# An adaptive-norm transformer block: the opening chain, the folding stages and the last pair of batches in a new order

**Trace summary.** How to read it: one execution, slowest core, us unless ns; L and a number is a source line. 1 busy time by engine, 2 the same in 40 slices (tenths; PEclk the granted TensorE clock), 3 DMA queues, 4 the chain that set the end, 5 groups by cost and what they waited for, 6 DMA issues and landing times.

```text
span 465.1 us, 7705 instructions
## 1 busy us (share of the span) xinstructions
PE 352.3 (76%) x2429; PEld 239.6 (52%) x2429; DVE 297.4 (64%) x642; ACT 299.1 (64%) x399; POOL 236.7 (51%) x634
## 2 busy tenths in 40 slices
PE   2866857887688879878986997798879778576453
PEld 2634635656465566646563746474556455335233
DVE  2332678667766777778876868676877675816442
ACT  4231343584669887878888878887987798454240
POOL 7242494357658653875487367537752622432120
PEclk9998578999899879988998889798978998979569
DMA  4402961098107643791649264727443780110000
GB/s 86 123 1 53 120 125 24 1 133 141 24 1 91 78 60 99 84 107 36 138 62 111 71 96 55 94 92 90 64 51 92 91 104 10 40 29 25 1 1 27
DMA packets 45008, 31.77 MB, mean 68 GB/s; under 512 B 11504, under 2 KB 43531, under 8 KB 44972
## 3 DMA queue, kind: packets, MB, share of 16 engines
q1 hardware_dynamic: 44972, 31.34, 43.9%
HBM read 10.29 MB, written 2.13 MB: 27 GB/s over the span
## 4 chain that ended last, share of the span: by engine, by line
PE 39%; POOL 19%; DVE 16%; ACT 12%; issue 10%; SPq 2%; DMA 1%; POOLq 0%; DVEq 0%; ACTq 0%
PE chainX L798 6%; PE score L873 5%; DVE prob L1469 3%; ACT sines L1089 3%; PE av L895 3%; PE chainP L782 3%; DVE prob L1465 3%; POOL var L1582 3%; PE av L813 2%; DVE stat L1259 2%; PE chainP L781 2%; ACT k_parts L1011 1%; SPq L411 1%; PE chainA L710 1%; POOL z L1592 1%
## 5 line engine op out<-in xcount | busy, mean ns | idle before, releaser
L1465 DVE SCALAR_TENSOR_TENSOR prob<-sines,score 128x1024 f32<-128x1024 f32 x64 | 77.3, 1217 | 31.8 <-ACT sines L1089 31.7
L1089 ACT ACTIVATE sines<-score 128x1024 f32<-128x1024 f32 x64 | 65.4, 1024 | 27.2 <-PE score L854 27.1
L1092 ACT ACTIVATE prob<-prob 128x1024 f32<-128x1024 f32 x64 | 66.6, 1049 | 21.8 <-DVE prob L1469 21.6
L1469 DVE SCALAR_TENSOR_TENSOR prob<-score,prob 128x1024 f32<-128x1024 f32 x64 | 75.5, 1214 | 7.1 <-PE score L873 6.8
L873 PE MATMUL score<-qs,ks 128*128 128x256 bf16 x256 | 45.2, 314 | 11.1 <-DVE prob L1469 5.6
L854 PE MATMUL score<-qf,kfpad 128*128 128x256 f16 x256 | 41.3, 289 | 13.4 <-DVE prob L1465 10.4
L873 PEld LDWEIGHTS score<-qs,ks 128*128 128x128 bf16 x256 | 25.7, 109 | 32.2 <-DVE prob L1465 11.3
L854 PEld LDWEIGHTS score<-qf,kfpad 128*128 128x128 f16 x256 | 25.4, 105 | 30.5 <-DVE prob L1465 17.3
L895 PE MATMUL av<-prob,v_T 128*32 128x256 f32 x512 | 34.4, 408 | 0.7 <-ACT wdn L1096 0.7
L1572 POOL TENSOR_TENSOR agg<-stat 128x4 f32<-128x4 f32 x21 | 4.3, 204 | 59.5 <-DVE stat L1259 59.5
L1005 ACT ACTIVATE q_parts<-chainA,cols 128x512 bf16<-128x512 f32 x24 | 16.3, 679 | 23.2 <-PE chainA L702 15.1
(11 more groups left out here) (322 smaller groups left out, 870.0 us busy)
## 6 DMA issues: line engine op xcount, KB each, us to landing
qs<-q_parts SPq DMA_DIRECT2D x64, 128.0 KB, 5.1
ks<-k_parts SPq DMA_DIRECT2D x64, 128.0 KB, 5.5
rows<-gate_rows SPq DMA_DIRECT2D x8, 512.0 KB, 3.9
x_a<-in_L_attn_x SPq DMA_DIRECT2D x8, 256.0 KB, 6.4
kfpad<-kf SPq DMA_DIRECT2D x32, 64.0 KB, 2.5
x_p<-in_L_attn_x SPq DMA_DIRECT2D x8, 256.0 KB, 6.1
out<-o_T SPq DMA_DIRECT2D x7, 256.0 KB, 2.4
prob<-in_L_wmod SPq DMA_DIRECT2D x1, 384.0 KB, 4.1
```

The costliest lines, as they stand in the source:

```text
L1089: fn(sines[:, m % 2, :], score[m % 2][:, :], ACT.Sin, scale=SIN_SCALE).then_inc(s["sin_done"], 1)
L1092: fn(prob[:, m, :], prob[:, m, :], ACT.Exp, scale=0.05).then_inc(s["exp_done"], 1)
L1465: v.scalar_tensor_tensor(prob[:, m, :], sines[:, m % 2, :], 10.0, score[m % 2][:, :], ALU.add, ALU.mult).then_inc(s["tile_read"], 1)
L1469: v.scalar_tensor_tensor(prob[:, m, :], score[m % 2][:, :], 2.5, prob[:, m, :], ALU.mult, ALU.add).then_inc(s["tile_read"], 1)
```

**Starting point.**

- time, median of 3 (range): 470.24 us (468.2 to 470.45)
- the profiled execution: 466.88 us, its span 465.1 us
- busy in the span: PE, DVE, ACT, POOL: 352.3, 297.4, 299.1, 236.7 us
- mean granted TensorE clock: 0.884 of full speed
- chain that ended last: PE, POOL, DVE, ACT, issue: 39%, 19%, 16%, 12%, 10%
- 0 to 14 us: PE, DVE, ACT, POOL busy: 5.11, 4.17, 6.13, 10.35 us
- 14 to 45 us: 21.27, 10.37, 7.59, 7.86 us
- 197 to 248 us: 42.83, 40.31, 42.59, 33.65 us
- 420 to 435 us: 8.42, 7.54, 8.61, 2.66 us
- 435 to 450 us: 7.29, 9.96, 2.32, 4.16 us

**Computes.**

```python
mod = (silu(c) @ wmod)                       # sa, ca, ga, sb, cb, gb per batch
h = layernorm(x) * (1 + ca) + sa
Q, K, V = h @ Wq + bq, h @ Wk + bk, h @ Wv + bv          # 8 heads of 16
qq, kq = Q @ Wc2q + bc2q, K @ Wc2q + bc2q                # 8 amplitudes per head
fid = (qq . kq) / max(|qq| * |kq|, 1e-8)
qw = fid * (1 + 0.1 * sin(pi * fid))
probs = softmax(0.5 * qw + 0.5 * (Q . K) / 4)
x1 = layernorm(h + (probs @ V) @ Wo + bo) * g1 + beta1
qm = (x1 @ W1 + b1) @ Wm + bm
qe = tanh(qm) * cos(qm * pi / 4)
x = x + ga * (layernorm(x1 + (qe @ Wqo + bqo) @ W2 + b2) * g2 + beta2)
h = layernorm(x) * (1 + cb) + sb
# 9 butterfly stages each on 512 features, up and down
x = x + gb * (W_con(butterfly_down(gelu(butterfly_up(h @ W_exp) + up_bias))) + biases)
```

**Modification.** The small vectors are loaded by ScalarE's queue instead of SyncE's, and Wv has a semaphore of its own. A_h comes before the weight transposes, and the products of first weights are in two groups. For pair 0, VectorE squares the amplitudes and makes the inverse norms (as GpSimd did), and the amplitudes' pieces come before the keys; A_k2, A_v, two of three folded products (p1, p2) and the butterfly columns follow cosine tile 0. w2 lies in g_F instead of sines. SETUP and FINAL are placed anew. In the last pair a dummy Silu precedes P_x1/0 on ScalarE and a dummy Gelu T_z/0, and both sines come before both tanhs. The diff, cut to its core:

```diff
+FIRST_ORDER = {
+    "pe": "modulation weights A_h shared biases A_qk A_q turns A_q1 A_q2 A_tk A_tq p0 A_k A_k1",
+    "act": "A_h A_q A_q1 A_q2 A_hk A_hq A_k A_k1",
+    "dve": "A_stats scalars A_qk A_n2 A_lk A_lq A_tk weights A_tq gates",
+    "pool": "A_stats A_norm zeros",
+}
...
-    "pe": ["A_q2+0 H0-1 H1-1 A_k+0 H2-1 A_k1+0 P_o0-1", "H3-1 A_k2+0 P_o1-1", "P_at-1 T_z-2", "P_u-1", "", "T_f0-2 A_v+0 T_f1-2", "T_f2-2", "P_x1-1 P_qm-1", "", "T_f3-2", "", "P_qe-1 P_y-1", "T_out-2", "H0+0", "H1+0", "", "T_z-1", "H2+0 T_f0-1 P_o0/0 H3+0 T_f1-1 T_f2-1 P_o1/1 P_at/0 T_f3-1 P_u/0 P_at/1 P_u/1 T_out-1 P_x1/0 P_x1/1 P_qm/0 P_qm/1 P_qe/0 P_qe/1 P_y/0 P_y/1 T_z/0 T_f0/0 T_f1/0 T_f2/0 T_z/1 T_f0/1 T_f3/0 T_f1/1 T_f2/1 T_f3/1 T_out/0 T_out/1"],
-    "act": ["A_k1+0 A_k2+0 E1-1", "P_at-1", "T_z-2", "A_hb+0", "", "T_f0-2 T_f1-2", "P_x1-1", "P_sin-1", "P_tanh-1 T_f2-2 P_qe-1 T_f3-2", "", "A_v+0", "", "", "", "", "", "", "E0+0 T_z-1 T_f0-1 E1+0 T_f1-1 T_f2-1 P_at/0 P_at/1 T_f3-1 P_x1/0 P_x1/1 P_sin/0 P_tanh/0 P_sin/1 P_tanh/1 P_qe/0 P_qe/1 T_z/0 T_f0/0 T_z/1 T_f1/0 T_f2/0 T_f0/1 T_f1/1 T_f2/1 T_f3/1 T_f3/0"],
-    "dve": ["P_o0-1 P_o1-1", "", "", "P_u-1", "", "P_x1-1", "P_qm-1", "", "", "", "P_y-1", "", "", "P_v-1 P_x2-1", "T_out-2", "", "P_o0/0", "P_o1/1 P_u/0 P_u/1 P_x1/0 P_x1/1 T_out-1 P_qm/0 P_rr/0 P_qm/1 P_rr/1 P_tanh/0 P_tanh/1 P_y/0 P_y/1 P_v/0 P_v/1 P_x2/0 P_z/0 P_x2/1 P_z/1 T_out/0 T_out/1"],
-    "pool": ["", "", "", "P_u-1", "", "", "", "P_rr-1", "", "", "", "P_tanh-1", "P_y-1", "P_x2-1", "T_out-2", "P_z-1", "", "P_o1/1 P_o0/0 P_u/0 P_u/1 T_out-1 P_y/0 P_y/1 P_x2/0 P_x2/1 P_z/0 P_z/1"],
+    "pe": ["A_q2+0 H0-1 A_k+0 H1-1 H2-1 P_o0-1 H3-1 P_o1-1", "A_k1+0 P_at-1", "P_u-1 A_k2+0", "T_z-2", "T_f0-2", "A_v+0 P_x1-1 P_qm-1", "", "P_qe-1", "T_f1-2 P_y-1", "T_f2-2", "", "T_f3-2", "", "T_out-2 H0+0", "H1+0", "", "", "P_o0/0 H2+0 T_z-1 P_at/0 H3+0 T_f0-1 P_o1/1 P_u/0 P_at/1 T_f1-1 P_u/1 T_f2-1 P_x1/0 P_x1/1 P_qm/0 P_qm/1 T_f3-1 P_qe/1 P_qe/0 P_y/0 P_y/1 T_out-1 T_z/0 T_f0/0 T_f1/0 T_f2/0 T_f3/0 T_z/1 T_f0/1 T_f1/1 T_f2/1 T_f3/1 T_out/0 T_out/1"],
+    "act": ["A_hb+0 E1-1", "P_at-1", "A_k1+0", "T_z-2 A_k2+0", "", "P_x1-1", "P_sin-1 P_tanh-1", "P_qe-1", "T_f0-2 T_f1-2 T_f2-2", "T_f3-2", "A_v+0", "", "", "E0+0", "", "", "", "T_z-1 P_at/0 E1+0 T_f0-1 P_at/1 T_f1-1 T_f2-1 P_x1/0 P_x1/1 P_sin/0 P_sin/1 P_tanh/1 P_tanh/0 P_qe/1 P_qe/0 T_f3-1 T_z/0 T_f0/0 T_z/1 T_f1/0 T_f2/0 T_f3/0 T_f0/1 T_f1/1 T_f2/1 T_f3/1"],
+    "dve": ["P_o0-1 P_o1-1", "P_u-1", "", "P_x1-1", "P_qm-1", "", "", "", "P_y-1", "", "", "P_v-1", "P_x2-1", "T_out-2", "", "", "", "P_o0/0 P_o1/1 P_u/0 P_x1/0 P_u/1 P_x1/1 P_qm/0 P_rr/0 P_qm/1 P_rr/1 P_tanh/1 P_tanh/0 P_y/0 P_y/1 P_v/0 P_x2/0 P_v/1 T_out-1 P_z/0 P_x2/1 P_z/1 T_out/0 T_out/1"],
+    "pool": ["P_u-1 P_rr-1", "", "P_tanh-1", "P_y-1 P_x2-1 T_out-2", "", "", "", "", "P_z-1", "P_o0/0", "", "", "", "P_o1/1", "", "", "P_u/0", "P_u/1 P_y/0 P_y/1 P_x2/0 T_out-1 P_z/0 P_x2/1 P_z/1"],
...
-    "pe": {(0, 2): "columns", (0, 4): "up0", (0, 5): "up1", (0, 7): "up2", (0, 9): "up3", (0, 10): "up4 up5", (0, 11): "up6", (0, 12): "up7", (1, 4): "dn0", (1, 7): "dn1", (1, 8): "dn2 dn3", (1, 10): "dn4", (1, 12): "dn5 dn6", (1, 15): "dn7"},
-    "dve": {(0, 0): "products", (0, 2): "columns updiag", (0, 3): "up0", (0, 6): "up1", (0, 7): "up2", (0, 9): "up3 up4", (0, 10): "up5 up6", (0, 13): "up7", (0, 15): "dndiag"},
-    "act": {(1, 4): "dn0", (1, 6): "dn1 dn2", (1, 7): "dn3", (1, 9): "dn4", (1, 10): "dn5", (1, 12): "dn6 dn7"},
-    "pool": {(0, 1): "up0 up1", (0, 4): "up2", (0, 6): "up3 up4", (0, 10): "up5", (0, 11): "up6 dn0", (0, 15): "dn1", (1, 5): "dn2", (1, 7): "dn3", (1, 10): "dn4", (1, 11): "dn5", (1, 12): "dn6"},
+    "pe": {(0, 0): "A_k2 A_v p1 p2 columns", (0, 1): "up0", (0, 4): "up1", (0, 5): "up2", (0, 7): "up3", (0, 8): "up4", (0, 9): "up5", (0, 13): "up6", (1, 0): "up7", (1, 4): "dn0 dn1", (1, 6): "dn2", (1, 7): "dn3", (1, 8): "dn4", (1, 9): "dn5", (1, 12): "dn6", (1, 13): "dn7"},
+    "dve": {(0, 0): "products columns updiag", (0, 2): "up0", (0, 3): "up1", (0, 4): "up2", (0, 6): "up3", (0, 7): "up4", (0, 10): "up5", (0, 14): "up6", (0, 15): "up7 dndiag"},
+    "act": {(0, 0): "A_k2 A_v", (0, 9): "A_hb", (1, 4): "dn0 dn1", (1, 6): "dn2", (1, 7): "dn3 dn4", (1, 9): "dn5", (1, 10): "dn6", (1, 12): "dn7"},
+    "pool": {(0, 0): "up0 up1 up2", (0, 3): "up3 up4", (0, 4): "up5", (0, 9): "up6", (0, 12): "dn0", (0, 15): "dn1", (1, 5): "dn2 dn3", (1, 7): "dn4", (1, 10): "dn5 dn6"},
...
@@ -423,20 +427,10 @@
             load(wmod, a["L0_wmod"], "w_mod")
             for w, name in ((wq, "L0_attn_Wq"), (wk, "L0_attn_Wk")):
                 load(w[:, :].rearrange("f (h d) -> f h d", h=H), a[name].rearrange("h f d -> f h d"))
-            vecs = [("L0_attn_bq", "h d -> (h d)"), ("L0_attn_bk", "h d -> (h d)"), ("L0_attn_bv", "h d -> (h d)"),
-                    ("L0_attn_bo", None), ("L0_attn_g1", None), ("L0_attn_beta1", None),
-                    ("L0_attn_b1", None), ("L0_ffn_up_bias", None)]
-            at = 0
-            for name, how in vecs:
-                v = a[name].rearrange(how) if how else a[name]
-                v = v.rearrange("(r n) -> r n", n=P)
-                load(vec_rows[at:at + v.shape[0], :], v)
-                at += v.shape[0]
-            assert at == 14
+            load(wc2q[:, :], a["L0_attn_Wc2q"].rearrange("h d q -> (h d) q"))
             load(wo[:, :], a["L0_attn_Wo"])
-            load(wc2q[:, :], a["L0_attn_Wc2q"].rearrange("h d q -> (h d) q"))
             load(bc2q_row, a["L0_attn_bc2q"].rearrange("h q -> (h q)").partition_broadcast(P))
-            load(wv[:, :].rearrange("f (h d) -> f h d", h=H), a["L0_attn_Wv"].rearrange("h f d -> f h d"))
+            load(wv[:, :].rearrange("f (h d) -> f h d", h=H), a["L0_attn_Wv"].rearrange("h f d -> f h d"), "w_v")
 
 
             for j, name in enumerate(("L0_attn_g2", "L0_attn_beta2", "L0_ffn_b_con", "L0_ffn_down_bias")):
...
@@ -587,20 +581,25 @@
                     last = mm(score[1][0:B, 512 + D * j:512 + D * j + D], sT, wmod[:, D * c:D * c + D],
                               start=True, stop=True)
                 last.then_inc(s["pr_mm"], 1)
+
+            def weight_transposes():
+
                 pe.wait_ge(s["w_first"], 16 * FIRST_LOADS)
                 transposes(cx_, [wq[:, :], wk[:, :]])
                 nc.tensor.transpose(av[:, 0:14], vec_rows, ident[0:14, 0:14]).then_inc(s["pr_mm"], 1)
-                pe.wait_ge(s["pr_ev"], 3)
-                mm(score[0][:, 512:513], wo[:, :], cols[:, BV:BV + 1], start=True, stop=True)\
-                        .then_inc(s["pr_mm"], 1)
-                chain_a("A_h", 0, 0)
+
+            def shared_products():
+
                 pe.wait_ge(s["pr_ev"], 5)
+                mm(score[0][:, 0:64], wqT, blk, start=True, stop=True)
+                mm(score[0][:, 64:128], wkT, blk, start=True, stop=True).then_inc(s["pr_mm"], 1)
+
+            def bias_products():
                 pe.wait_ge(s["pr_silu"], 2)
-                nc.tensor.transpose(av[:, BQ_D:BK_D + 1], vec_d, ident[0:2, 0:2])
-                mm(score[0][:, 0:64], wqT, blk, start=True, stop=True)
-                mm(score[0][:, 64:128], wkT, blk, start=True, stop=True)
-                mm(score[0][:, 128:192], bcasts, blk, start=True, stop=True)
-                mm(score[0][:, 192:256], bcast1, blk, start=True, stop=True).then_inc(s["pr_mm"], 1)
+                mm(score[0][:, 512:576], bcasts, blk, start=True, stop=True)
+                mm(score[0][:, 576:640], bcast1, blk, start=True, stop=True)
+                mm(score[0][:, 640:641], wo[:, :], cols[:, BV:BV + 1], start=True, stop=True)
+                nc.tensor.transpose(av[:, BQ_D:BK_D + 1], vec_d, ident[0:2, 0:2]).then_inc(s["pr_mm"], 1)
 
             def rest_transposes():
                 pe.wait_ge(s["w_rest"], 16 * REST_LOADS)
...
                 elif step in ("A_k1", "A_k2"):
                     piece = HI if step == "A_k1" else MID
@@ -715,13 +719,15 @@
                         .then_inc(s["A_kmm"], 1)
                 elif step == "A_v":
                     pe.wait_ge(s["k_ready"], 3 * n + 3)
+                    if first(n):
+                        pe.wait_ge(s["w_v"], 16)
                     for t in range(T):
...
-                        pe.wait_ge(s["v_ready"], 1)
...
+            for step in FIRST_ORDER["pe"].split():
+                if step == "modulation":
+                    modulation()
+                elif step == "weights":
+                    weight_transposes()
+                elif step == "shared":
...
                 elif step == "P_x1":
+                    if h == 0:
+                        fn(idle[:, :], zero[:, :], ACT.Silu)
                     act.wait_ge(*due("P_tx1", n + 1, h))
...
                 if step == "T_z":
+                    if h == 0:
+                        fn(idle[:, :], zero[:, :], ACT.Gelu)
                     act.wait_ge(s["modP_in"], 16 * (n + 1))
...
+                        if step[0] == "A":
```

(132 more changed lines are left out.)

**Effect.** The edit saved 5.0% of the run time.

The changed kernel takes 446.0 us (median of 4, 444.65 to 446.52) against 470.35 us (median of 4, 468.2 to 470.51): the ratio is 0.9499, 95% interval 0.9455 to 0.9544. That is 24.35 us less, where 17 were forecast. The two profiled executions took 466.88 and 446.52 us, with spans of 465.1 and 444.3 us, so the traces show 20.8 us of it: the profiled execution of before was shorter than any of its four timed ones, that of the changed kernel the longest of its four.

What follows compares the result with a forecast made beforehand. The prediction took the kernel as a single chain at its two ends, with six pairs between untouched. From 470.2 us it took 12 (opening), 3.8 (tables) and 2 (down product): 452.5, rounded to 453 us; range 446 to 462.

Steps and rivals of the forecast that it cites:

- a way in which time could be lost: Pair 0: TensorE's burst after tile 0 and GpSimd folding matrices lose the early start, T_out-1 costs more; near 473 us; slower 0.03.
- First cosines near 31 us, 14 us sooner, 12 kept at the end of pair 0: Opening: first cosine matmul moves from 44.84 us to near 31 us; 12 us of that lasts through pair 0.
- the four savings: Opening, ahead of the first cosines: about 3.5 us loads and early A_h, 3 us norms, 5 us pieces, 3 us products.
- norms on VectorE: Opening: making the amplitudes' norms on VectorE instead of by small GpSimd operations saves 3 us.
- pieces ahead of keys: Opening: making the amplitudes' half-precision pieces ahead of keys saves 5 us.
- products placed later: Opening: placing the folding of feed-forward weights behind TensorE's amplitude transposes saves 3 us.
- sooner weight transposes: Opening: shorter loads and an early A_h, with transposes no longer held by Wv's load, save about 3.5 us.
- the second tile had waited for the next pair's normalisation anyway: Pair 0, between cosine tiles 0 and 1: this earlier wait offsets about 6 us more TensorE work; 12 us kept.
- The tables: Last pair: sines together and one table loaded while ScalarE waits remove 3.8 us of 1.28 us loads on the chain.
- The reordered last pair, taken as even: Last pair: its new order of steps itself neither gains nor loses time.
- The down product of the pair before moved, 2 us: End: the 3.57 us product moves behind P_y/1, where TensorE waits for statistics; 2 us counted as gained.

**Why the prediction was right in direction and short in size.**

- **The main cause.** The kernel became 24.35 us faster, 17.35 were forecast (453 us, range 446 to 462; it measured 446.0, at the very edge). Of the gain, 16.6 us come from the opening and the folding stages together and 7.8 us from the last pair: with the last body's table and table loads as before, the kernel took 453.8 us. The largest single part is where the stages that fold the butterflies into weights are placed: with all of them back in their old tiles, and all else changed, the kernel took 457.1 us, 11.1 more (6.9 in its trace). The prediction spoke of the folding only as a way in which time could be lost.
- **What the folding places do.** They are products that TensorE does between attention tiles and that wait for copies on VectorE or ScalarE. In body 1, with the down stages alone in their old tiles, the body took 54.0 us in place of 47.1 to 49.7, and the kernel 451.2 us: ScalarE waited 4.64 us among its exponentials for the last down product, which TensorE's queue had behind the last dot tile. Up stages 3 to 7 are worth less: with them in the old tiles the kernel took 448.3 us, 2.3 more, not clear of the spread, and 1.5 us more by the second sine of body 1. With all folding stages old that sine came 4.4 us later than in the changed kernel, so 2.9 us are left for the butterfly columns, the first three up stages and GpSimd's matrices of body 0, which were not taken apart. TensorE's granted clock moved with the waits (0.88 in the dot tiles of body 0 with all stages old, 1.00 in the changed kernel) and its share is not separated either.
- **First cosines near 31 us, 14 us sooner, 12 kept at the end of pair 0: half of it, and luck for the rest.** They came at 34.26 us, 10.6 sooner. In the trace three of the four savings came as forecast: 3.2 us by norms on VectorE, 5.2 by pieces ahead of keys, 2.9 by products placed later. The fourth, sooner weight transposes (9.05 us against 11.71), gave 1.45 us at the amplitudes (17.88 against 19.33) in place of 3.5, since two VectorE operations behind them took 2.75 us instead of 0.47 beside a GpSimd memset, and TensorE waited 2.34 us behind these. And 2.2 us went between the amplitudes' transposes and tile 0, where TensorE's queue now has a folded product, the keys and their first remainder. At the second sine nothing was left (47.3 us against 46.9): values, products and columns between tiles 0 and 1 took all of it. The prediction took off only 2 us for them, arguing that the second tile had waited for the next pair's normalisation anyway; it had not. Before the change the products of the first two tiles ran in one go (x8 from 44.84 us) and their sines as well (x2 from 45.91), and only the third tile waited. What the new opening was worth in the end is 5.5 us by medians (16.6 less 11.1), and 6.4 us in the trace by the second sine of body 1, with all folding stages in their old tiles. The gain of body 0 came near the booked 12 us (10.8 at that sine) only because the folding places, which had no term, brought 4.4 there. With the pieces alone behind keys and values again the kernel took 450.8 us, 4.8 more. Norms on VectorE and the second load queue were not tried alone.
- **The tables: right.** 3.8 us were forecast, for three loads of 1.28 us between the last pair's sines and tanhs. With the loads back the kernel took 451.0 us; they cost 3.5 to 3.8 us against a trace that runs in step with it, and 4.4 in the last stretch against the changed kernel's own. The Trainium skill, in ScalarE: Activation LUTs, "Table sets: the hidden batching unit", advises to batch activations by table set, and this agrees. Its 2.7 us for a table load does not: here the next activation starts 0.02 us after a load of 1.28 us.
- **The reordered last pair, taken as even: wrong.** TensorE stood 4.41 us for z of the pair before, and the last pair's first output transposes were queued behind it and a hidden product. With only that order put back the kernel took 450.8 us, 4.8 more, 3.1 to 3.9 of it in the last stretch. This term of the sum was nought and should have been about 4; the row with the wait was in the trace of before.
- **The down product of the pair before moved, 2 us: little or nothing seen.** Order and tables add to 6.7 to 8.3 us in the traces, and the end brings 7.5 to 8.3 in all, so whichever trace they are set against, at most 0.8 us is left for this move (by medians they add to 9.8 us, more than the 7.8 of the end). The forecast let TensorE do the product in a wait for statistics. It is there, but takes 6.55 us, where TensorE's granted clock was 0.56, and 3.57 us in the old place, where it was 1.00; and VectorE has that pair's output step ahead of the last pair's z, so that z, whose statistics were ready at 419.86 us, started only at 421.77, behind the product. The move was not undone alone.

**What to carry to other kernels.**

When small set-up work is spread between the tiles of a pipeline by hand, ask for each piece which in-order queue stands still for it, on both of the engines it joins: a copy placed among one engine's tiles while its product is behind another's last tile cost 4.6 us at one place, and all the misplacements together (11.1 us) outweighed the shorter start (5.5 us) here. An earlier first tile is worth only what the second and third tiles keep of it, so follow the start of each tile, not of the first, and compare two kernels at a point that no moved piece of work straddles. At the end of a kernel let the last chain's steps go ahead of the work of the pair before, and leave no table load between dependent steps.

**What the runs showed of the hardware that was not expected.**

**VectorE stood still for a GpSimd memset.** In the changed kernel the two operations that spread the biases took 2.75 us and ended just after the memset (13.16 and 13.02 us), as in the seven other traces with the new opening, 0.1 to 0.2 us after it each time:

```profile
9.50 3.52 POOL L1786 MEMSET kfpad<- 128x4096 f16 x1
...
10.41 2.75 DVE L1201 TENSOR_SCALAR xh<-ident,cols 128x128 f32<-128x128 f32 x2
```

In the kernel before the same two began as the memset ended, and took 0.47 us:

```profile
9.53 3.52 POOL L1716 MEMSET kfpad<- 128x4096 f16 x1
...
13.07 0.47 DVE L1161 TENSOR_SCALAR xh<-ident,cols 128x128 f32<-128x128 f32 x2
```

The Trainium skill, SBUF — State Buffer, "SBUF: two separate sides", says that GpSimd and VectorE operations in a two-port mode share one pair of ports as an exclusive lock held for the whole instruction, so that the loser blocks. The trace agrees, though it doesn't show in which mode the two operations ran. The copies out of PSUM just ahead (0.41 us at 10.08) were not held up.

**The same product took 1.8 times as long in its new place.** Windows of the changed kernel (stretch, us, busy time of PE, PEld, DVE, ACT, POOL, granted clock, DMA share, GB/s):

```profile
404.00:410.00 6.00, 3.83 (x16) 1.68 (x16) 3.13 (x20) 2.60 (x10) 0.00 (x0) 0.73 0.00 1
410.00:414.50 4.50, 4.50 (x12) 2.72 (x12) 1.27 (x9) 2.03 (x3) 0.61 (x1) 0.50 0.01 4
414.50:421.20 6.70, 6.62 (x33) 6.42 (x32) 4.69 (x25) 0.00 (x0) 1.47 (x3) 0.56 0.00 0
```

and of the kernel before:

```profile
418.00:421.50 3.50, 2.90 (x19) 2.10 (x19) 1.98 (x13) 1.43 (x4) 0.00 (x0) 1.00 0.00 0
421.50:425.20 3.70, 3.70 (x36) 3.70 (x35) 2.69 (x14) 0.00 (x0) 1.40 (x2) 1.00 0.03 7
```

Before, the product followed products of the attention output and the feed-forward, with TensorE busy for 2.90 of 3.5 us, and ran at 1.00, the 2.4 GHz level. Now it follows a stretch in which TensorE was busy for 3.83 of 6 us and one at 0.50, and runs nearly throughout at 0.50, the 1.2 GHz level. In the six other traces that have it in its new place it took 5.2 to 6.8 us: work moved into a gap is paid at the gap's clock.
